# Adjacency messages: two products and their edge products replaced by one product with a gated mixing matrix

## The diff under test

The gates scale rows of a message, so the three terms are one product: for each batch the matrix gate_in * in_mat + gate_out * out_mat + gate_loop * identity is built (the first term on ACT, the others on DVE), its four 128x128 blocks are transposed on PE into bank 7 and copied to SBUF by ACT, and one float32 product of 256 columns a batch follows. The gated edge biases are written by ACT and DVE into banks 4 and 5 before, and the product accumulates onto them (start=False); a pair of matmuls at the start of the kernel writes those banks once. The sum comes out in PSUM, and relu and residual read it there. Around it, work has moved between quarters and steps: the second layer norm is done one step later and has one buffer, the transposes of the next group stand in quarters 0 and 2, those of the first group read the layer norm's result in SBUF in place of a load, and the router's softmax comes one expert later in the first full group.

```diff
-            def gate_in(s, j, p):
-
-                act.wait_ge(s_msg, s * 2 + p + 1)
-                if p == 0:
-                    act.wait_ge(s_gate, s + 1)
-                    if some(s - 2):
-                        act.wait_ge(s_acc, s)
-                        act.wait_ge(s_x2st[j % 2], (s // 2) * 16 if isinstance(s, int) else s * 8 - 8 * (j % 2))
-                for q in (2 * p, 2 * p + 1):
-                    ins = nc.scalar.activation(t_ring[:, j % 2, q, :], bank[:, 4, (q % 2) * D:(q % 2 + 1) * D],
-                                               ACT.Copy, scale=gates[:, j % 2, q, 0:1])
-                ins.then_inc(s_t1, 1)
+            def mix_in(s, j):
+
+                act.wait_ge(s_gate, s + 1)
+                if some(s - 1):
+                    act.wait_ge(s_mixT_ps, s)
+                else:
+                    act.wait_ge(s_setup, 3)
+                for q in range(Q):
+                    ins = nc.scalar.activation(mix[:, q * P:(q + 1) * P], in_mat[:], ACT.Copy,
+                                               scale=gates[:, j % 2, q, 0:1])
+                ins.then_inc(s_mix1, 1)
+
+            def seed_in(s, j):
+
+                if some(s - 1):
+                    act.wait_ge(s_x1, s)
+                else:
+                    act.wait_ge(s_bits, 1)
+                    act.wait_ge(s_const, 16 * N_CONST)
+                for q in range(Q):
+                    ins = nc.scalar.activation(out_ps[:, q], edge[:, 0, :], ACT.Copy, scale=gates[:, j % 2, q, 0:1])
+                ins.then_inc(s_seed1, 1)
+
+            def copy_mixT(s):
+
+                act.wait_ge(s_mixT_ps, s + 1)
+                if some(s - 1):
+                    act.wait_ge(s_msg, s)
+                nc.scalar.activation(mixT[:], bank[:, 7, :], ACT.Copy).then_inc(s_mixT, 1)
...
@@ -651,7 +683,7 @@
 
                 act.wait_ge(s_prod, s * (Q * NG) + Q * NG)
                 if some(s - 2):
-                    act.wait_ge(s_x1, s - 1)
+                    act.wait_ge(s_seed2, s - 1)
                 nc.scalar.activation(gates[:, j % 2], logit[:, j % 2], ACT.Sigmoid).then_inc(s_gate, 1)
 
             def slot(k, j):
@@ -664,10 +696,18 @@
                         act.wait_ge(s_bn, 4)
                     if some(u0 + i):
                         relu1(u0 + i, e, (z1, z1_odd)[e % 2], 2)
-                    if i < 2 and some(s):
-                        gate_in(s, j, i)
-                    if i < 2 and j % 2 == 1 and some(tn):
-                        x_hi(tn, j // 2, i, 6 + i)
+                    if i == 0 and some(s):
+                        seed_in(s, j)
+                    if i == 1 and some(s):
+                        copy_mixT(s)
+                    if i == 2 and some(s - 1):
+                        norm2(s - 1, j - 1)
+                    if isinstance(s, int) and s == 1:
+                        if i == 3:
+                            x_hi(0, 0, 0, 6)
+                            x_hi(0, 0, 1, 7)
+                    elif i in (0, 2) and j % 2 == 1 and some(tn):
+                        x_hi(tn, j // 2, i // 2, 6 + i // 2)
                     if some(u0 + i - 2):
                         relu2(u0 + i - 2, (e - 2) % E, (2, 3))
                     if i < 2 and some(s + 1, NQ):
@@ -677,10 +717,9 @@
                         weight_hi(m, m % 2, w_cols(m // 2), m % WRING, m // WRING * 16 + 16)
                     if i == 2 and j == 1 and some(k - 1):
                         weight_hi(None, 2, bass.ds((k - 1) * WCOLS, WCOLS), 0, (NW // WRING + k + 1) * 16)
-                    if i == 3 and some(s):
-                        norm2(s, j)
                     if i == 3 and some(s + 1, NQ):
                         sigmoid(s + 1, j + 1)
+                        mix_in(s + 1, j + 1)
                     if i == 3 and j == 3 and isinstance(k, int) and k == NQ // RING - 1:
                         weight_hi(None, 2, bass.ds(k * WCOLS, WCOLS), 0, (NW // WRING + k + 2) * 16)
 
...
-            def add_out(s, j, p):
-
-                dve.wait_ge(s_t1, s * 2 + p + 1)
-                for q in (2 * p, 2 * p + 1):
-                    t = t_ring[:, j % 2, q, :]
-                    ins = nc.vector.scalar_tensor_tensor(t, bank[:, 5, (q % 2) * D:(q % 2 + 1) * D],
-                                                         gates[:, j % 2, q, 1:2], t, ALU.mult, ALU.add)
-                ins.then_inc(s_t2, 1)
-
-            def add_loop(s, j):
-
-                dve.wait_ge(s_t2, s * 2 + 2)
+            def mix_out(s, j):
+
+                dve.wait_ge(s_mix1, s + 1)
                 for q in range(Q):
-                    t = t_ring[:, j % 2, q, :]
-                    ins = nc.vector.scalar_tensor_tensor(t, h_ring[:, j % 2, q, :], gates[:, j % 2, q, 2:3], t,
-                                                         ALU.mult, ALU.add)
-                ins.then_inc(s_t3, 1)
+                    m = mix[:, q * P:(q + 1) * P]
+                    ins = nc.vector.scalar_tensor_tensor(m, out_mat[:], gates[:, j % 2, q, 1:2], m, ALU.mult, ALU.add)
+                ins.then_inc(s_mix2, 1)
+
+            def mix_loop(s, j):
+
+                dve.wait_ge(s_mix2, s + 1)
+                for q in range(Q):
+                    m = mix[:, q * P:(q + 1) * P]
+                    ins = nc.vector.scalar_tensor_tensor(m, ident[:], gates[:, j % 2, q, 2:3], m, ALU.mult, ALU.add)
+                ins.then_inc(s_mix3, 1)
+
+            def seed_out(s, j):
+
+                dve.wait_ge(s_seed1, s + 1)
+                for q in range(Q):
+                    ins = nc.vector.scalar_tensor_tensor(out_ps[:, q], edge[:, 1, :], gates[:, j % 2, q, 1:2],
+                                                         out_ps[:, q], ALU.mult, ALU.add)
+                ins.then_inc(s_seed2, 1)
 
             def make_x1(s, j):
 
-                dve.wait_ge(s_t3, s + 1)
+                dve.wait_ge(s_msg, s + 1)
                 nc.vector.scalar_tensor_tensor(
                     x_ring[:, j % RING].rearrange("p q d -> p (q d)"),
-                    t_ring[:, j % 2].rearrange("p q d -> p (q d)"), 0.0,
+                    out_ps.rearrange("p q d -> p (q d)"), 0.0,
                     x_ring[:, j % RING].rearrange("p q d -> p (q d)"), ALU.max, ALU.add).then_inc(s_x1, 1)
...
@@ -856,33 +893,37 @@
                 u0 = first_unit(k, j)
                 tn = tile_of(k, j) + 1
                 for i in range(4):
-                    if i == 1 and some(s + 2, NQ):
+                    if i == 0 and some(s - 1):
+                        stats_done(1, s - 1)
+                    if i == 3 and some(s + 2, NQ):
                         stats_done(0, s + 2)
                     if some(u0 + i):
                         split1_hi(u0 + i, i % 2, (z1, z1_odd)[i % 2])
-                    if i == 1 and some(s + 2, NQ):
+                    if i == 0 and some(s - 1):
+                        mean_var(1, mv2[:, (j - 1) % 2])
+                    if i == 3 and some(s + 2, NQ):
                         mean_var(0, mv1[:, j % 2])
-                    if i < 2 and some(s):
-                        add_out(s, j, i)
-                    if i in (1, 2) and j % 2 == 1 and some(tn):
-                        x_lo(tn, j // 2, i - 1, 5 + i)
-                    if i == 0 and some(s + 2, NQ):
+                    if i == 0 and some(s):
+                        mix_out(s, j)
+                        mix_loop(s, j)
+                    if i == 1 and some(s):
+                        seed_out(s, j)
+                    if isinstance(s, int) and s == 1:
+                        if i == 3:
+                            x_lo(0, 0, 0, 6)
+                            x_lo(0, 0, 1, 7)
+                    elif i in (1, 3) and j % 2 == 1 and some(tn):
+                        x_lo(tn, j // 2, i // 2, 6 + i // 2)
+                    if i in (1, 2) and some(s + 1, NQ):
+                        gate_logits(s + 1, j + 1, i - 1)
+                    if i == 2 and some(s + 2, NQ):
                         dve.wait_ge(s_x[(j + 2) % RING], ((s + 2) // RING) * 16 + 16 if isinstance(s, int)
                                     else (k + (j + 2) // RING) * 16 + 16)
                         stats(0, x_ring[:, (j + 2) % RING], s + 2)
-                    if i == 1 and isinstance(s, int) and s == -1:
-                        edges()
-                    if i == 1 and some(s):
-                        add_loop(s, j)
+                    if i == 3 and some(s):
                         make_x1(s, j)
-                    if i == 2 and some(s):
                         dve.wait_ge(s_x1, s + 1)
                         stats(1, x_ring[:, j % RING], s)
-                        stats_done(1, s)
-                    if i >= 2 and some(s + 1, NQ):
-                        gate_logits(s + 1, j + 1, i - 2)
-                    if i == 2 and some(s):
-                        mean_var(1, mv2[:, j % 2])
...
@@ -948,40 +989,44 @@
                         output(f - 1, 1 - par, e - 3)
```

(109 more changed lines are left out.)

164 lines of the change are left out of this document (76 added, 88 removed).

## The program it belongs to

```python
h = layernorm(x)
origin = where(adj <= 0, adj, 1.0)
h_in = einsum('mn,bnd->bmd', origin * adj, h)
msg_in = (h_in + edge_bias) * sigmoid(h @ gate_weight + bias_gate)
h_out = einsum('mn,bnd->bmd', origin.T * adj, h)
msg_out = (h_out + out_edge_bias) * sigmoid(h @ out_gate_weight + out_bias_gate)
msg_loop = h * sigmoid(h @ loop_gate)
x = x + relu(msg_in + msg_out + msg_loop)
# then x = x + experts(layernorm(x)): 8 experts of three 256x256 layers each,
# weighted by a softmax over the mean of layernorm(x) over all batches
```

## Where the time went without the edit

| | |
|---|---|
| time, median of 3 runs | 2416.91 us (2415.93 to 2421.01) |
| time of the profiled execution | 2418.9 us |
| its span | 2417.1 us |
| PE busy | 2354.6 us (97%) |
| DVE busy | 1835.7 us (76%) |
| ACT busy | 1042.0 us (43%) |
| POOL busy | 1046.6 us (43%) |
| PE's share of the chain that ended last | 93%, of which line 1036 has 4% and lines 1039 and 1037 1% each |

### Profiler output for the unedited kernel

One profiled execution on the slowest core, in us unless ns is written; L12 is line 12 of the kernel. 1 busy time (PEld: TensorE's weight loads), 2 busy tenths in 40 slices (PEclk: granted clock), 3 DMA queues, 4 the chain that ended last, 5 costly groups with the idle time before them and its releaser, 6 DMA issues.

```text
span 2417.1 us, 31769 instructions
## 1 busy us (share of the span) xinstructions
PE 2354.6 (97%) x10329; PEld 1891.2 (78%) x10329; DVE 1835.7 (76%) x2742; ACT 1042.0 (43%) x1567; POOL 1046.6 (43%) x612
## 2 busy tenths in 40 slices
PE   4899999999999999999999999999999999999998
PEld 2677777777777777888888888888888888888887
DVE  5766556665656655688888889888888888888876
ACT  2566666666666664433233232332332332233332
POOL 4666666666666654434223223223223223223333
PEclk7999999999999999999999999999999999999999
DMA  4343333344433332012222222222222222222221
GB/s 131 118 153 140 144 147 143 134 151 150 155 136 139 140 130 79 11 52 87 70 72 87 70 76 82 70 79 79 70 79 79 70 78 80 70 75 83 70 70 44
DMA packets 95490, 235.31 MB, mean 97 GB/s; under 512 B 8154, under 2 KB 48258, under 8 KB 95362
## 3 DMA queue, kind: packets, MB, share of 16 engines
q1 hardware_dynamic: 94066, 232.98, 27.6%
q10 hardware_dynamic: 1296, 0.66, 0.1%
HBM read 120.36 MB, written 113.25 MB: 97 GB/s over the span
## 4 chain that ended last, share of the span: by engine, by line
PE 93%; DMA 1%; ACT 1%; issue 0%; DVE 0%; SPq 0%; DVEq 0%; ACTq 0%
PE bank L1047 28%; PE bank L1049 28%; PE bank L1054 28%; PE bank L1036 4%; PE bank L1023 1%; PE bank L1132 1%; DMA x_in<-x_scratch 1%; PE bank L1039 1%; PE bank L1037 1%; ACT z L586 0%; SPq L316 0%; ACT t_ring L646 0%; DVE w_soft L964 0%; PE bank L1174 0%; PE bank L1156 0%
## 5 line engine op out<-in xcount | busy, mean ns | idle before, releaser
L586 ACT ACTIVATE z<-bank,bn_shift,bn_scale 128x512 f32<-128x512 f32 x904 | 698.5, 779 | 1028.4 <-PE bank L1054 979.9
L487 POOL TENSOR_TENSOR h1l<-z,h1h 128x1024 fp32r<-128x1024 f32 x196 | 524.9, 2678 | 1113.7 <-DVE h1h L852 1113.7
L1047 PE MATMUL bank<-h1h,w_hi 128*128 128x512 f32 x1024 | 411.3, 402 | 1.5 <-ACT z L586 1.5
L1047 PE MATMUL bank<-xh,w_hi 128*128 128x512 f32 x1024 | 400.1, 391 | 10.9 <-issue 5.0
L1049 PE MATMUL bank<-h1h,w_lo 128*128 128x512 f32 x1024 | 400.6, 391 | 0.0
L1049 PE MATMUL bank<-xh,w_lo 128*128 128x512 f32 x1024 | 398.9, 390 | 0.0
L852 DVE CAST h1h<-z 128x1024 fp32r<-128x1024 f32 x196 | 135.6, 692 | 294.8 <-PE bank L1054 287.9
L895 DVE TENSOR_TENSOR z<-z,w_bcast 128x1024 f32<-128x1024 f32 x136 | 338.0, 2485 | 10.9
L1054 PE MATMUL bank<-xl,w_hi 128*128 128x512 f32 x1024 | 316.9, 391 | 5.3 <-DVE xl L844 5.3
L1054 PE MATMUL bank<-h1l,w_hi 128*128 128x512 f32 x1024 | 315.5, 389 | 0.0
L905 DVE CAST h2h<-z 128x1024 fp32r<-128x1024 f32 x136 | 228.3, 1679 | 37.6 <-PE bank L1054 34.4
(11 more groups left out here) (112 smaller groups left out, 3426.5 us busy)
## 6 DMA issues: line engine op xcount, KB each, us to landing
z_scratch<-z SPq DMA_DIRECT2D x120, 512.0 KB, 2.6
z2d<-z_scratch SPq DMA_DIRECT2D x120, 512.0 KB, 3.4
x_in<-x_scratch SPq DMA_DIRECT2D x49, 512.0 KB, 4.1
x_ring<-in_x_dram SPq DMA_DIRECT2D x32, 512.0 KB, 4.2
x_scratch<-x_ring SPq DMA_DIRECT2D x32, 512.0 KB, 3.4
x_scratch<-t_ring SPq DMA_DIRECT2D x32, 512.0 KB, 2.9
out_dram<-x_in SPq DMA_DIRECT2D x17, 512.0 KB, 5.9
x_def<-x_scratch SPq DMA_DIRECT2D x15, 512.0 KB, 5.2
```

The costliest lines, as they stand in the source:

```text
L487: nc.gpsimd.tensor_tensor(h1l[:, par], z[:], h1h[:, par].bitcast(F32), ALU.subtract).then_inc(s_h1l, 1)
L586: return nc.scalar.activation(z, bank[:, b, :], ACT.Relu, bias=bn_shift[:, layer, i:i + 1], scale=bn_scale[:, layer, i:i + 1])
L1047: nc.tensor.matmul(dst, w_at(w_hi, n, e, c, h), hi[:, rows], start=(first and c == 0), stop=False)
```

## Timing with the edit

The edit cost 9.1% of the run time.

The changed kernel takes 2635.51 us (median; 2634.27 to 2641.52) beside 2417.09 us before: 1.0911 times the time, interval 1.0896 to 1.0925, so 218 us slower.

A forecast was written before the change was run, and what follows sets the result against it. PE was taken to bound the kernel where the change acts (399.15 of 400 us busy). 2416.9 - 93 + 13 = 2337 us, likeliest put at 2333 since gaps may be fewer; range 2318 to 2352.

The forecast's parts named there:

- 93 us off PE: Message work on PE: a step costs 2.2 us and saves 3.1 us; 30 of the 32 steps count, 93 us.
- gave 13 back: Losses set against the gain: 5 us in the head, 3 us for the router, 5 us of small gaps.
- What PE saves: Messages of one step on PE: 5.30 us dropped, replaced by products and transposes of 2.2 us, saving 3.1 us.
- the other engines keep up: Stage where PE is full: ACT, with about 1.5 us more per step, stays below PE as steps shrink to 24.4 us.
- small gaps of 5 us in all: PE's idle time from ACT's added work per step: 5 us in all, possibly fewer.
- The way to the slower side: ACT and DVE, chained gates to product, hold PE over 3.3 us every step: about 2425 us; chance of slower 0.03.
- The head: Start of the kernel: first tile's low half delayed 6.5 us on DVE, partly repaid by SBUF transposes; 5 us lost.
- the twelve gate reductions: On DVE in the head, ahead of the first tile's low half: 12 times 0.54, 6.5 us.
- The router one expert later: Router weights come one expert later, costing perhaps 3 us once.

## Looking back

### Why the prediction was wrong

The prediction was 2333 us; the kernel took 2635.5. Its sum took 93 us off PE and gave 13 back.

- **What PE saves: right.** A step's messages were to shrink from 5.30 us of PE to 2.2; they measured 2.14. The products are not what made the kernel slow.
- **That the other engines keep up ("as long as the other engines keep up"), with small gaps of 5 us in all: wrong, and this is the step that failed.** It compared the busy time of ACT and DVE with the length of a step. They stayed below it (DVE 242.84 of 400 us) and PE still waited, since each engine works in a fixed order and what counts is how soon one result follows the other. Behind the first expert product PE waited 99.7 us for the load of the next group's second layer norm, 76.9 for the mixing matrix and 40.5 for the low half of the next group's input, 217.1 us in place of 7.5 before and of the 5 forecast.
- **The main cause of the slowdown is where the change put two things.** The load of the next group's second layer norm is issued at the end of a step behind two other 512 KB transfers, and PE needs it without the 2.65 us of message products that used to stand ahead of its use. In one step before, it was issued at 654.35 us and PE used it at 658.33, having waited 0.26 us; after, it was issued at 644.97 us, when PE had just run out of work, and used at 651.81. PE waited 99.7 us for it in all; with the load alone issued a half step earlier the kernel took 2545.6 us (90 less), with it only put ahead of the two transfers 2593.5 us (42 less). And the sums that finish the mixing matrix stood on DVE behind a cast that waits for PE, and beside the POOL subtraction that this cast releases. PE waited 95.4 us for them, head included; with the sums alone put ahead of the cast the kernel took 2520.8 us (115 less). With both, and DVE's operation for the low half of the next input put earlier in its quarter, it took 2400.1 us (235 less), 0.7% faster than before the change.
- **The clock multiplied it.** Nothing in the prediction priced it. Behind many waits of 2.1 to 7 us PE ran for some microseconds at a granted clock of 0.50 to 0.78, and between 200 and 600 us the mean was 0.90. Two steps took 70.2 us: 48.8 of work at full clock, 14.6 of waits, 7 for the clock and small gaps, about 100 us over the stage's 15 pairs. From the first expert product to the product that spreads the router's weights it took 1084.2 us against 858.8, 225 more; with the 93 us that should have been gained, 318 us had to be found. The three waits grew by 210 of them, and the 100 us above fill the rest. PE's busy time tells the same: it was 2356.0 us, no less than the 2354.6 before, though the work had shrunk by some 93 us, and with the three orders repaired it was 2275.8. The clock followed the idle time and was not lowered by the new products: with the waits mostly gone it was 0.99 with the same products. The Trainium skill, TensorE: Matmul & The Clock Gate, section "What's actually happening", says that the throttled state is the default and activity releases it; the traces agree, with 0.61 and 0.71 in the 5 us behind a wait of 3.3 us, and 1.00 once PE had worked on.
- **The way to the slower side was named and underpriced.** The prediction had the chain gates, matrix, transposes, copy, product hold PE 3.3 us a step for 2425 us (30 such steps on top of 2333 us give 2432), with a chance of 0.03. The mixing matrix did hold PE by 2.6 to 3.8 us a step; the load and the clock were left out.
- **The head: wrong in sign.** 5 us were to be lost there. The first expert product came at 50.3 us, not 64.7: the transposes that read SBUF spared an 18.5 us wait for a store and a load, and no cost of the twelve gate reductions (6.5 us in the sum) shows beside it.
- **The router one expert later: too low.** 3 us were forecast. PE waited 5.1 us once for the first weighted input of the third expert layer (h2h), and ran behind it at a lowered clock (0.83 over 10 us). From the product that spreads the router's weights to the end it is 1505.2 us against 1493.6, 11.6 more. Most of what the 5.1 us leave is idle time for which the profile shows no releaser, 11.5 us in place of 5.0; it was not explained.
- **What is left of the forecast gain.** With the three orders repaired the kernel was at 2400 and not 2333 us. From the first expert product to the product that spreads the router's weights it took 833.3 us, 25.5 less than before the change and not 93; behind that it took 1508.7 us, 15 more. Part of what is missing is DVE beside POOL: with POOL's running sum also moved out of the way of the mixing sums the kernel took 2390.7 us, and 18 of the 25 waits for the matrix were gone. Four DVE sums with both operands in SBUF took 3.29 us in place of 1.14 beside a POOL operation of 2.51 us. The Trainium skill, SBUF — State Buffer, section "Who interferes with whom", says that a DVE instruction with two SBUF inputs contends with a GpSimd instruction that reads SBUF; the trace agrees, with those numbers. The gate reductions, which the change moved between quarters, meet POOL in the same way: their mean was 541 ns before, 718 in the changed kernel, 777 with the three repairs and 904 with POOL's sum moved onto them, and the wait for the low half rose from 26.9 to 29.8 us with it. They stand ahead of the operation for the low half of the next input, and about 27 us of waits for it stay; putting it earlier in its quarter did not cure them (alone it made the kernel 20 us slower, 2655.1). That the reductions make this wait is read from the order and the durations, and no run moved them. A stand of DVE of some 3 us at each turn of the loop costs PE a few microseconds more. The rest was not taken apart. Whether the kernel is better with that third edit left out was not run.

### What to carry to other kernels

On an engine that is full, removed work is worth its time only if each thing it next needs is ready that much sooner, so walk through one new step and ask for every operand when it is issued, behind what, and what used to run in the meantime. The removed work itself was the cover of a load here. An engine's busy share says nothing of this. Ask also beside what each moved operation will run. And once PE has waits of 2 us and more in each step, add the clock to their price.

### What was not expected of the hardware

- The price of a wait: taking away 77 us of PE's waits made the kernel 115 us faster. The granted clock was 0.61 and 0.71 in the two stretches of 2.5 us behind a wait of 3.27 us and 0.58 in one behind a wait of 2.12 us, but 1.00 behind one of 3.15 us.
- A small DVE operation with two inputs in SBUF, 0.35 us long, can last as long as a whole POOL operation: one took 2.53 us beside a POOL operation of 2.40 us. Four of them took 3.17 and 3.29 us beside POOL operations of 2.37 and 2.51 us, 5.22 us beside two of 2.39 us, and 1.14 us else.
- A 512 KB load issued behind two other transfers of that size, the first 1.6 us earlier, landed after 6.5 us (median); ahead of them after 4.4 us; 3.9 us before the change.
- At the turn of the loop DVE stood 2.94 to 3.88 us with nothing in the profile that it waited for, in three kernels in which the mixing sums come first in the step, with POOL idle in one of them. In the kernel with only the mixing sums put first PE did not wait for it.
